# Token lists of a mixture-of-experts block built in five groups instead of all at once

## The edit

The lists are built in five groups of 2, 4, 4, 4 and 2 experts. The first group is built ahead of the experts; group k + 1 is built during expert k, for k from 0 to 3. One round of 64 matmuls serves a whole group: the flags of its members stand side by side as up to 128 weight columns, their values as up to 128 moving columns, and only the diagonal blocks of the product are read. All flags and tile values are now VectorE's, row values stay with ScalarE, between the gelus. The list matmuls write into bank 0 of `ring` (the first group: bank 3). The first four experts are unrolled instead of two. The buffers of the flags take the room of the router's buffers. Besides, slots and digits are laid out by expert and then tile, so that the casts are contiguous; in the search the next candidate is one exclusive-or with a mask that is prepared during the matmul; `above` is written by the pass that counts it; and the prefix sums read their ones from PSUM.

```diff
+    GROUPS = ((0, 2), (2, 6), (6, 10), (10, 14), (14, 16))
+    NG, MAXG = len(GROUPS), 4
+    HEAD = 4
...
-            for k in range(first, 2):
+            for k in range(first, HEAD):
                 stages(Place(k // 2, k % 2), k)
-            with eng.Fori(1, E // 2 - 1) as i:
+            with eng.Fori(HEAD // 2, E // 2 - 1) as i:
...
+        def group_of(k):
+            return k + 1 if k is not None and 0 <= k and k + 1 < NG else None
...
+            def list_round(g):                                   # sync
+                a, b = GROUPS[g]
+                eng.wait_ge(list_read, g + 1)
+                eng.dma_start(list_tab[a:b].rearrange("e (l h) -> (e l) h", l=LO), lists[0:LO * (b - a), g]).then_inc(list_stored, 16)
+                eng.wait_ge(list_stored, 16 * g + 16)
+                eng.dma_start(slots[:, a:b], list_tab[a:b].rearrange("e (p s) -> p e s", p=P)).then_inc(slots_in[g], 16)
...
+                    if k is not None and k < HEAD:               # gpsimd, ahead of a gather
+                        for g in range(NG):
+                            if GROUPS[g][0] == c.n or (k == HEAD - 1 and GROUPS[g][0] > c.n):
+                                eng.wait_ge(slots_in[g], 16)
...
+            eng.activation(ps_tr[:, :, :].rearrange("p a b -> p (a b)"), ones[:, :], ACT.Copy).then_inc(ones_ready, 1)
...
+                        g = group_of(k)                          # scalar, after gelu j
+                        if g is not None and 2 <= j < 2 + members(g):
+                            row_values(g, j - 2)
...
-            def listed(c):                                       # tensor
-                eng.wait_ge(hot_lo_ready, c.n + 1)
-                eng.wait_ge(row_values_ready, c.n + 1)
-                eng.wait_ge(tile_values_ready[c.parity], c.pair + 1)
-                c.wait(eng, list_read, c.n - 1)
+            def listed(g, bank):
+                n = members(g)
+                eng.wait_ge(hot_lo_ready, g + 1)
+                eng.wait_ge(row_values_ready, GROUPS[g][1])
+                eng.wait_ge(tile_values_ready, g + 1)
                 for t in range(NT):
-                    mm = eng.matmul(ps_y[0:LO, c.parity, 0:2 * HI], hot_lo[:, c.parity, :, t],
-                                    values[:, c.parity, :, :, t].rearrange("p v h -> p (v h)"),
+                    mm = eng.matmul(ring[0:LO * n, bank, 0:DIG * n], hot_lo[:, 0:n, :, t].rearrange("p e l -> p (e l)"),
+                                    values[:, 0:n, :, :, t].rearrange("p e v h -> p (e v h)"),
                                     start=t == 0, stop=t == NT - 1)
                 mm.then_inc(list_done, 1)
...
-            eng.wait_ge(list_read, E)
+            listed(0, RING - 1)
+            eng.wait_ge(list_read, 1)
...
+                if group_of(k) is not None:                      # between the transposes of k + 1 and the w2 matmuls of k
+                    eng.wait_ge(hid_ready, KF * at.n + KF - RING + 1)
+                    listed(group_of(k), 0)
...
+                if b is not None:                                # vector: search
+                    eng.tensor_scalar(bits[:, 1:2], bits[:, 3:4], (3 << b) >> 1, None, ALU.bitwise_xor)
...
-                if b:
-                    eng.tensor_scalar(bits[:, 1:2], bits[:, 0:1], 1 << (b - 1), None, ALU.bitwise_or)
                 got = total(signed[:, :], bits[:, 3:4].bitcast(F32), ALU.is_ge, b)
                 link(eng.tensor_scalar(bits[:, 2:3], got, sign[:, 1:2], None, ALU.is_ge))
-                if b:
-                    eng.scalar_tensor_tensor(bits[:, 3:4], bits[:, 2:3], b, bits[:, 1:2],
-                                             ALU.logical_shift_left, ALU.bitwise_or)
-                link(eng.scalar_tensor_tensor(bits[:, 0:1], bits[:, 2:3], b, bits[:, 0:1],
+                link(eng.scalar_tensor_tensor(bits[:, 3:4], bits[:, 2:3], b, bits[:, 1:2],
                                               ALU.logical_shift_left, ALU.bitwise_or))
...
+            def hot_stage(g):
+                a, b = GROUPS[g]
+                n = b - a
+                if g:
+                    eng.wait_ge(list_done, g)
+                eng.tensor_tensor(hot_hi[:, 0:n], iota_hi[:, :, :].unsqueeze(1).broadcast_to([P, n, HI, NT]),
+                                  hi_b[:, a:b].unsqueeze(2).broadcast_to([P, n, HI, NT]), ALU.is_equal).then_inc(hot_hi_ready, 1)
+                eng.tensor_tensor(hot_lo[:, 0:n], iota_lo[:, :, :].unsqueeze(1).broadcast_to([P, n, LO, NT]),
+                                  lo_b[:, a:b].unsqueeze(2).broadcast_to([P, n, LO, NT]), ALU.is_equal).then_inc(hot_lo_ready, 1)
+                eng.wait_ge(hot_hi_ready, g + 1)
+                eng.tensor_tensor(values[:, 0:n, 1], hot_hi[:, 0:n],
+                                  tile_no[:, :].unsqueeze(1).unsqueeze(1).broadcast_to([P, n, HI, NT]), ALU.mult).then_inc(tile_values_ready, 1)
+
+            def list_stage(g, bank):
+                n = members(g)
+                eng.wait_ge(list_done, g + 1)
+                eng.tensor_copy(part_sum[0:LO * n, 0:DIG * n], ring[0:LO * n, bank, 0:DIG * n]).then_inc(list_sum, 1)
+                eng.wait_ge(list_sum, g + 1)
+                for e in range(n):
+                    rows_e, at_e = slice(LO * e, LO * e + LO), DIG * e
+                    ins = eng.scalar_tensor_tensor(lists[rows_e, g], part_sum[rows_e, at_e + HI:at_e + DIG], float(P),
+                                                   part_sum[rows_e, at_e:at_e + HI], ALU.mult, ALU.add)
+                ins.then_inc(list_read, 1)
...
+            hot_stage(0)
+            shares_stage()                                       # with list_stage(0) ahead of the last multiplications
...
             def stages(at, k):
+                if group_of(k) is not None:
+                    hot_stage(group_of(k))
                 if has(k, 1) and (k is None or k >= -1):
                     ...                                          # xe of expert k + 1
+                if group_of(k) is not None:
+                    list_stage(group_of(k), 0)
```

More of the change, by code:

```diff
@@ L522, in experts_block @@
     LO, HI = 32, CAP // 32
+    DIG = 2 * HI
+    GROUPS = ((0, 2), (2, 6), (6, 10), (10, 14), (14, 16))
+    NG, MAXG = len(GROUPS), 4
+    HEAD = 4
     SLOTS = CAP // P
@@ L537, in experts_block @@
         ident = sb("ident", [P, P])
-        xt = sb("xt", [P, 2, TB, D])
-        xn = sb("xn", [P, 2, TB, D])
         stats = sb("stats", [P, TB, 6])
@@ L546, in experts_block @@
         hscale = sb("hscale", [P, TB])
-        xcols = sb("xcols", [P, 2, KD, CH])
         w_router = sb("w_router", [P, KD, E])
@@ L557, in experts_block @@
         signed = sb("signed", [P, SPAN])
-        flags = sb("flags", [P, SPAN])
         above = sb("above", [P, SPAN])
@@ L578, in experts_block @@
         bits = sb("bits", [P, 4], U32)
-        slot_i = sb("slot_i", [P, NQ, NJ, E], mybir.dt.int32)
-        digit_i = sb("digit_i", [P, 2, NQ, NJ, E], mybir.dt.int32)
+        slot_i = sb("slot_i", [P, E, NT], mybir.dt.int32)
+        digit_i = sb("digit_i", [P, 2, E, NT], mybir.dt.int32)
         lo_b = sb("lo_b", [P, E, NT], BF16)
@@ L589, in experts_block @@
         tile_no = sb("tile_no", [P, NT], BF16)
[L590 to L594, removed]
+        values = sb("values", [P, MAXG, 2, HI, NT], BF16)
+        part_sum = sb("part_sum", [P, MAXG * DIG])
+        lists = sb("lists", [P, NG, HI], U32)
         slots = sb("slots", [P, E, SLOTS], U32)
@@ L608, in experts_block @@
         ye = sb("ye", [P, 2, SLOTS, D])
+        with ExitStack() as routing:
+            xt = routing.enter_context(nc.sbuf_tensor(tag + "xt", [P, 2, TB, D], F32))
+            xn = routing.enter_context(nc.sbuf_tensor(tag + "xn", [P, 2, TB, D], F32))
+            xcols = routing.enter_context(nc.sbuf_tensor(tag + "xcols", [P, 2, KD, CH], F32))
+        hot_lo = sb("hot_lo", [P, MAXG, LO, NT], BF16)
+        hot_hi = sb("hot_hi", [P, MAXG, HI, NT], BF16)
         RING = 4
@@ L624, in experts_block @@
         shares_ready, shares_stored = sem("shares_ready"), sem("shares_stored")
+        ones_ready = sem("ones_ready")
         hot_hi_ready, hot_lo_ready, list_done, list_read = sem("hot_hi_ready"), sem("hot_lo_ready"), sem("list_done"), sem("list_read")
-        row_values_ready, tile_values_ready = sem("row_values_ready"), [sem("tile_values_ready0"), sem("tile_values_ready1")]
-        list_stored, slots_in = sem("list_stored"), sem("slots_in")
+        row_values_ready, tile_values_ready = sem("row_values_ready"), sem("tile_values_ready")
+        list_stored, slots_in = sem("list_stored"), [sem(f"slots_in{g}") for g in range(NG)]
         w_in = [sem("w_in0"), sem("w_in1")]
@@ L646, in experts, with members @@
                 stages(Place(k // 2, k % 2), k)
[L648 to L652, removed]
+        def group_of(k):
+            return k + 1 if k is not None and 0 <= k and k + 1 < NG else None
+        def members(g):
+            return GROUPS[g][1] - GROUPS[g][0]
```

(95 more changed lines are left out.)

## What the kernel has to compute

```python
def _L0_ffn_ref(x, norm_weight, router_weight, router_bias, fc1_weight, fc1_bias, fc2_weight, fc2_bias):
    ...
    logits = xn @ router_weight.T + router_bias
    probs = jax.nn.softmax(logits, axis=-1)
    _, idx = jax.lax.top_k(logits.T, top_k)          # 512 tokens of each expert
    xe = xn[idx]
    h = jnp.einsum('ecd,efd->ecf', xe, fc1_weight) + fc1_bias[:, None, :]
    h = jax.nn.gelu(h, approximate=False)
    y = jnp.einsum('ecf,edf->ecd', h, fc2_weight) + fc2_bias[:, None, :]
    gates = jnp.take_along_axis(probs.T, idx, axis=1)
    contrib = (y * gates[:, :, None]).reshape(-1, d)
    output = jnp.zeros((n_tokens, d), dtype=x.dtype).at[flat_idx].add(contrib)
    ...                                              # divided by the sum of a token's gates
```

## Baseline

| | |
|---|---|
| median of 3 runs | 4341.23 us (4339.98 to 4346.04) |
| the profiled execution's own time | 4342.63 us |
| its span in the trace | 4340.9 us |
| PE busy | 3687.4 us (85%) |
| DVE busy | 2674.0 us (62%) |
| POOL busy | 2173.2 us (50%) |
| ACT busy | 1905.0 us (44%) |

### Its profile

How to read it: one execution, slowest core, us unless ns; L and a number is a source line. 1 busy time by engine, 2 the same in 40 slices (tenths; PEclk the granted TensorE clock), 3 DMA queues, 4 the chain that set the end, 5 groups by cost and what they waited for, 6 DMA issues and landing times. The chain is left out here.

```text
span 4340.9 us, 47932 instructions
## 1 busy us (share of the span) xinstructions
PE 3687.4 (85%) x16250; PEld 2426.6 (56%) x16250; DVE 2674.0 (62%) x4154; ACT 1905.0 (44%) x2906; POOL 2173.2 (50%) x1142
## 2 busy tenths in 40 slices
PE   6999999975499996788888888888888867189999
PEld 3555555564466663455555555555555557176666
DVE  5444444447711113798899899998899996851111
ACT  3323333311121222777777777777777752022211
POOL 0000000000233331899999999999999980033332
PEclk8999999975599998888999899998899975569999
DMA  1000000033034443000000000000000005114443
GB/s 62 30 29 29 29 29 24 20 93 119 10 88 110 121 116 110 10 6 15 15 15 15 15 15 15 15 15 15 15 15 10 10 10 162 39 24 121 121 122 66
DMA packets 195571, 206.55 MB, mean 48 GB/s; under 512 B 37824, under 2 KB 182080, under 8 KB 195408
## 3 DMA queue, kind: packets, MB, share of 16 engines
q1 hardware_dynamic: 170832, 169.87, 12.7%
q0 software_dynamic: 24576, 34.62, 4.4%
HBM read 153.01 MB, written 51.45 MB: 47 GB/s over the span
## 5 line engine op out<-in xcount | busy, mean ns | idle before, releaser
L1415 POOL TENSOR_TENSOR b_hc<-b_du,b_b_all 128x1024 f32<-128x1024 f32 x512 | 1198.7, 2369 | 117.1 <-PE b_ps_y L1728 103.3
L1560 ACT ACTIVATE b_ps_a<-b_delta,b_a_log 128x512 f32<-128x512 f32 x1024 | 688.0, 690 | 255.5 <-DVE b_hc L1834 250.9
L1728 PEld LDWEIGHTS b_ps_y<-b_ident,b_hc 128*128 128x128 f32 x4096 | 546.6, 157 | 198.1 <-issue 88.1
L1834 DVE TENSOR_TENSOR_SCAN b_hc<-b_ps_a,b_carry,b_hc 128x512 f32<-128x512 f32 x512 | 624.5, 1266 | 44.5 <-ACT b_ps_a L1560 25.2
L1728 PE MATMUL b_ps_y<-b_ident,b_hc 128*128 128x128 f32 x4096 | 616.5, 301 | 32.8 <-POOL b_hc L1425 32.8
L1834 DVE TENSOR_TENSOR_SCAN b_hc<-b_ps_a,b_hc 128x512 f32<-128x512 f32 x512 | 607.8, 1215 | 50.6 <-ACT b_ps_a L1560 29.6
L1849 DVE TENSOR_TENSOR b_hc<-b_hc,b_ps_c 128x1024 f32<-128x1024 f32 x352 | 422.4, 1200 | 53.3 <-PE b_ps_c L1735 52.4
L228 POOL TENSOR_TENSOR a_sq<-a_hs 128x1024 f32<-128x1024 f32 x16 | 30.9, 1932 | 795.1 <-DVE a_hs L496 795.1
L1425 POOL TENSOR_TENSOR b_hc<-b_hc,b_c_some 128x1024 f32<-128x1024 f32 x160 | 379.0, 2369 | 7.2 <-DVE b_carry L1840 3.7
L360 PE MATMUL a_ring<-a_h,a_w_mlp 128*128 128x512 f32 x768 | 349.6, 617 | 0.0
L281 ACT ACTIVATE a_g<-a_ring,a_table 128x512 f32<-128x512 f32 x96 | 66.0, 687 | 467.6 <-PE a_ring L360 467.6
(11 more groups left out here) (386 smaller groups left out, 6004.7 us busy)
## 6 DMA issues: line engine op xcount, KB each, us to landing
f_w<-in_f_w SPq DMA_DIRECT2D x32, 1024.0 KB, 7.8
g_w<-in_f_w SPq DMA_DIRECT2D x32, 1024.0 KB, 7.7
b_xr<-x SPq DMA_DIRECT2D x17, 512.0 KB, 4.4
a_xt<-in_x SPq DMA_DIRECT2D x16, 512.0 KB, 4.0
a_xr<-in_x SPq DMA_DIRECT2D x16, 512.0 KB, 4.7
x<-a_yt SPq DMA_DIRECT2D x16, 512.0 KB, 3.2
f_xt<-x SPq DMA_DIRECT2D x16, 512.0 KB, 4.4
rows_tab<-f_xn SPq DMA_DIRECT2D x16, 512.0 KB, 3.2
```

Source lines behind the costliest of these rows:

```text
L1415: eng.tensor_tensor(hc[:, u % RING], du[:, Hu % 2, 2 * i:2 * i + 2], b_all[:, n].unsqueeze(1).broadcast_to([P, 2, CH]), ALU.mult).then_inc ...
L1560: eng.activation(ps_a[:, q % BANKS], delta[:, H % 2, 2 * i + j], ACT.Exp, scale=a_log[:, 2 * i + j, n:n + 1]).then_inc(a_ready, 1)
L1728: mm = eng.matmul(ps_y[:, t, j * P:j * P + P], hc[:, m % RING, j, t * P:t * P + P], ident[:, :], start=False, stop=m % NS == NS - 1, is_tr ...
L1834: eng.tensor_tensor_scan(h, ps_a[:, (2 * m + j) % BANKS], h, first, ALU.mult, ALU.add).then_inc(scanned, 1)
```

## Timing with the edit

New time over old: 1.0043, so close to no change.

The changed kernel took 4359.88 us (median of 6 runs, 4358.28 to 4361.72) against 4341.05 us before (6 runs beside it): a ratio of 1.0043, with a 95% interval of 1.003 to 1.0055. It is slower by 18.8 us, where 73 us less were forecast. The profiled execution's span is 4357.6 us against 4340.9 us.

What follows compares the result with a forecast made beforehand. Building all lists before the first expert was taken to bind. Per block, 54 us won less 16 us for four rounds gave net 38, 76 in two, shaded to 73: 4268 us, range 4250 to 4292.

Steps and rivals of the forecast that it cites:

- The gain ahead of the experts: Between the search and the first expert, in each experts block: the first expert was to start 54 us earlier.
- the search and prefix sums: Ahead of the experts: one small VectorE step less per search round, about 4.6 us, and no separate `above` pass, 0.8 us.
- the digits: Ahead of the experts: about 4 us saved, as two casts of 2.45 us become contiguous and `taken` moves.
- the stretch from the first flags to the first expert: Ahead of the first expert: two lists instead of sixteen, 34 us where 78 us stand, so 44 us less.
- Ones in PSUM: In the prefix sums ahead of the experts: reading the ones from PSUM was counted as nothing.
- The cover: Inside the first experts: VectorE's about 10 us for four experts should be covered by expert matmuls of 14 us.
- The feared way to a slower kernel: Inside the first experts: uncovered rounds, each early expert waiting about 20 us, about 4393 us; chance of slower 0.04.
- TensorE's price of a round: List matmuls inside the first experts: 4 us a group, 16 us a block, wider ones running at the higher clock.

## Review

### Why the prediction was wrong

The prediction expected about 54 us less ahead of the experts in each of the two blocks (its terms add up to 53.4), about 16 us more inside them for four rounds (a round is the 64 list matmuls of one group), and 4268 us in all. The kernel took 4359.88 us against 4341.05 us.

- **The gain ahead of the experts was right.** The first expert starts 50.7 us earlier in the first block and 52.7 us in the second. In the first block the search and prefix sums gave 4.5 us (93.3 to 88.8 us until the slots are read back; 5.4 us forecast), the digits 4.2 us (8.15 to 3.92; 4 forecast), and the stretch from the first flags to the first expert 42.0 us (79.0 to 37.0; 44 forecast, counted from 0.6 us after the first flags). Ones in PSUM were counted as nothing, and each prefix scan takes 2.29 us before and after.
- **The cover was right.** VectorE compares and multiplies a group of four in about 9 us under 14 us of `w1` matmuls, and TensorE waits for no flags, lists or gathers inside the experts. The feared way to a slower kernel, rounds that nothing covers, did not come about.
- **The step that failed is TensorE's price of a round: 4 us were forecast for a group, 16 us for the four rounds of a block; they cost 57 to 59 us.** The forecast took the 58 ns of a 32-column list matmul as a price per matmul, which a wider one would keep because it runs at the higher clock. In this layout it was a price per column, 58 ns at 32 columns, 113 at 64, 219 at 128, and the higher clock bought nothing. A round of four takes 14.03 us, and the `w2` matmuls behind it 16.09 instead of 13.98 us.
- **The main cause is shown: the list matmuls stream an operand whose columns stand 128 bytes apart, and this read, not the array, sets their pace.** In two stretches of 3.40 us within one round, 18 list matmuls touch the one at a granted clock of 1.00 and 17 the one at 0.50. With only the moving operand made contiguous, the same grouped kernel took 4302.4 us, 0.9895 of the kernel before (0.9878 to 0.9911), which took 4346.16 us beside it, and a round of four 5.89 us. With only the weights made contiguous it stayed at 4363.72 us and 14.09 us. With both contiguous it took 4299.77 us, and the first round of four 3.74 us. That this is close to the 4 us that were forecast is luck: the 58 ns behind the forecast were the price of 32 columns with a step, and those of 3.74 us are of 128 columns without one. The Trainium skill says on the page "Advanced Engine Details and Errata", section "SBUF Cachelines", that an access pattern which enters another 16-byte line with each access is penalised; it gives no price. The runs here agree that a step costs time, 219 ns against 58 ns for the same matmul, but as only one step was run they don't show the size of a line.
- **The clock added the smaller part.** During a round of stepped list matmuls the granted clock fell from 1.00 to 0.50, and the `w2` matmuls behind it started at 0.54: 2.1 us in each of four rounds, about 8 us a block. In the variants with a contiguous moving operand, rounds of four of 3.74 us and 5.89 us ran at 1.00 throughout, and the next `w2` matmuls took 14.03 us again.
- **Why grouping didn't make the list matmuls cheaper.** One matmul of 128 columns replaces four of 32, but only the diagonal quarter of its product is used, and with a price per column four times the width is four times the time. The sixteen lists cost TensorE 59.6 us of busy time a block before; the five rounds take 7.26 + 3 x 14.03 + 7.29 = 56.6 us. Before, these matmuls stood in a stretch of 79.0 us of which VectorE was busy in 52.7 and GpSimd in 30.1; the change put four of the five rounds between an expert's own matmuls, where TensorE was busy in 231.4 of 232.0 us before the change.
- **What stays open.** The profiled spans differ by 16.7 us, and the two experts blocks account for about 12 of them (6.4 and 6.0). The rest lies in stretches that the change doesn't touch: the state-space block between them took 1911.3 us in the profiled execution before and 1918.7 us in that after, and the stretch ahead of the first search 1028.2 and 1025.0 us. The code of these stretches is the same in all kernels, and the variants took 1918.6 us (both operands contiguous), 1913.6 us (weights) and 1915.6 us (moving operand) in the state-space block. No run was made on that, and its cause is open.
- **What of the forecast is missing even with contiguous operands.** With everything contiguous the kernel was 46 us faster than the kernel before beside it (4299.77 against 4346.16 us), not 73. In that layout VectorE takes 8.68 instead of 4.42 us to compare the low digits of a group. This left TensorE waiting 3.73 us ahead of two rounds a block, and those rounds took 5.36 us, at a granted clock of 0.67, instead of 3.74, which is about 11 us a block.

### What to carry to other kernels

The time of a short matmul in a trace is a price for one shape and one layout. Before it is carried to a wider shape, find a second shape in the trace, or ask whether it goes with the columns and whether the operands are contiguous in a partition. An equal pitch at two granted clocks is a sign that something other than the array, such as the operand reads, sets the pace; it can be read from a single trace, and a run with another layout then shows whether it is the reads. Work that is moved between the matmuls of an engine with no idle time costs its full time there (here 57 to 59 us a block), so look to the layout of its operands before moving it.

### What the runs showed of the hardware that was not expected

- A bf16 list matmul with a moving operand at a step of 128 bytes takes 1.7 to 1.8 ns a column: 58 ns at 32 columns (seen at a granted clock of 0.50 alone), 113 at 64 and 219 at 128 (the same at 1.00 and 0.50). With both operands contiguous and the clock at 1.00 it took 35 ns at 64 and 58 ns at 128 columns.
- Stepped weights beside a contiguous moving operand: 92 ns for 128 columns, but 113 ns for 64. The Trainium skill, page "TensorE: Matmul & The Clock Gate", section "Weight-path perf modes — Fast Weight Load (FWL) and DoubleRow", says that a faster weight load is switched on when there are 128 weights and the type isn't FP32. That would fit, but no run here shows that it is the reason.
- TensorE's granted clock went from 1.00 to 0.50 within a round of 64 stepped list matmuls (14.03 us) in which its matmul row was never idle; through the first round of 64 contiguous ones (3.74 us) it stayed at 1.00.
